# A bias folded into centred first-layer weights, through a constant 1 in the normalised row

## What was changed

The columns of W1 and Wg are centred: from each column its mean over the 512 rows is taken, and b1/512 is added to every element. The shift of the normalised row gets a constant 1. Since the normalised row has a mean of zero, the row plus 1, times the centred weights plus b1/512, is the old product plus b1. The sums of the columns come from four matmuls with a matrix of ones in step 0, two VectorE operations make the new weights from them, and only then are they split into halves. The bias is now broadcast to 128 partitions. The matmul of the bias in every tile is gone, and so are the two halves of the bias.

```diff
--- before.py
+++ after.py
@@ -1052,7 +1052,7 @@
         w1_raw, w2_raw = w.sb("w1_raw", [P, C, FG]), w.sb("w2_raw", [P, HC + 1, D])
         w1 = [w.sb(f"w1{i}", [P, C, FG], F32R) for i in "hl"]
         w2, w2_lo = w.sb("w2", [P, HC + 1, D], F32R), w.sb("w2_lo", [P, HC, D], F32R)
-        b1_raw, b1 = w.sb("b1_raw", [P, FG]), w.sb("b1", [P, FG], F32R)
+        b1_raw = w.sb("b1_raw", [P, FG])
         bp = w.sb("bp", [P, D], F32R)
         one_raw, one = w.sb("one_raw", [P, PT]), w.sb("one", [P, PT], F32R)
         expert = w.sb("expert", [PT, NE])
@@ -1084,7 +1084,8 @@
         one_set, w2_in = w.sem("one_set"), w.sem("w2_in")
         product_done, eps_set, eps_done = w.sem("product_done"), w.sem("eps_set"), w.sem("eps_done")
         eps = w.sb("eps", [PT, 1])
-        zeroed, expert_set, w_in, w_hi, w_lo, expert_done = (w.sem(n) for n in ("zeroed", "expert_set", "w_in", "w_hi", "w_lo", "expert_done"))
+        zeroed, expert_set, w_in, w_sum, w_centred, w_hi, w_lo, expert_done = (w.sem(n) for n in (
+            "zeroed", "expert_set", "w_in", "w_sum", "w_centred", "w_hi", "w_lo", "expert_done"))
         p_in, q_in, x_in, o_out = ([w.sem(f"{n}{i}") for i in range(2)] for n in ("p_in", "q_in", "x_in", "o_out"))
         relu_done, ss_done, floor_done, rnorm_done, h_done, xh_done = (w.sem(n) for n in (
             "relu_done", "ss_done", "floor_done", "rnorm_done", "h_done", "xh_done"))
@@ -1116,7 +1117,7 @@
             sp.dma_start(w1_raw[:, :, FE:FG], arg["L0_ffn_Wg"].rearrange("(c p) e -> p c e", p=P)).then_inc(w_in, 16)
             for e in range(NE):
                 sp.dma_start(w1_raw[:, :, e * HE:(e + 1) * HE], arg["L0_ffn_W1"][e].rearrange("(c p) f -> p c f", p=P)).then_inc(w_in, 16)
-            sp.dma_start(b1_raw[0:2 * S, 0:FE], arg["L0_ffn_b1"].rearrange("(o e) f -> o (e f)", o=1).partition_broadcast(2 * S)).then_inc(w_in, 16)
+            sp.dma_start(b1_raw[:, 0:FE], arg["L0_ffn_b1"].rearrange("(o e) f -> o (e f)", o=1).partition_broadcast(P)).then_inc(w_in, 16)
             w2_rows = arg["L0_ffn_W2"].rearrange("e f n -> (e f) n")
             sp.dma_start(w2_raw[:, 0:2, :], w2_rows.rearrange("(c p) n -> p c n", p=P)).then_inc(w2_in, 16)
             for i in range(3):
@@ -1184,7 +1185,7 @@
                     pool.tensor_tensor(product[:, :], mv[:, r, 0:1], rstd[:, r:r + 1], ALU.mult).then_inc(product_done, 1)
                     pool.wait_ge(product_done, n + 1)
                     alone(pool, w.pool_waited)
-                    pool.tensor_scalar(shift[:, r:r + 1], product[:, :], -1.0, None, ALU.mult).then_inc(shift_done, 1)
+                    pool.tensor_scalar(shift[:, r:r + 1], product[:, :], -1.0, 1.0, ALU.mult, ALU.add).then_inc(shift_done, 1)
 
                 n, jn = s + 1, (j + 1) % J
                 if ok(n):
@@ -1228,7 +1229,7 @@
                 if ok(n):
 
                     if isinstance(s, int) and s == U:
-                        pe.wait_ge(w_lo, 5)
+                        pe.wait_ge(w_lo, 4)
                     pe.wait_ge(ts_lo, 2 * (n + 1))
                     need(pe, res_done, n - 1)
                     for c in range(HC):
@@ -1253,18 +1254,22 @@
                     for c in range(HC + 1):
                         mm = pe.transpose(b_ts[:, c * PT:(c + 1) * PT], sh[:, jn, c * P:(c + 1) * P], k.ident[0:PT, 0:PT])
                     mm.then_inc(ts_full, 1)
+                if isinstance(s, int) and s == 0:
+                    pe.wait_ge(w_in, 16 * (NE + 2))
+                    for c in range(C):
+                        mm = pe.matmul(b_w1[:, 0:FG], k.ones[:, :], w1_raw[:, c, :], start=c == 0, stop=c == C - 1)
+                    mm.then_inc(w_sum, 1)
                 if isinstance(s, int) and s == 2:
-                    pe.wait_ge(w_lo, 3)
+                    pe.wait_ge(w_lo, 2)
                 n = s - 2
                 if ok(n):
 
                     pe.wait_ge(ty_lo, n + 1)
 
                     need(pe, gelu_done, n)
-                    pe.matmul(b_w1[0:PT, 0:FG], one[:, :], b1[:, :], start=True, stop=False)
                     for c in range(C):
                         part = slice(c * PT, (c + 1) * PT)
-                        mm = three(pe, b_w1[0:PT, 0:FG], yt[0][:, j % 2, part], yt[1][:, j % 2, part], w1[0][:, c, :], w1[1][:, c, :], False, c == C - 1)
+                        mm = three(pe, b_w1[0:PT, 0:FG], yt[0][:, j % 2, part], yt[1][:, j % 2, part], w1[0][:, c, :], w1[1][:, c, :], c == 0, c == C - 1)
                     mm.then_inc(hid_full, 1)
             steps(pe, body)
 
@@ -1276,8 +1281,7 @@
             act.activation(one[:, :], one_raw[:, :], ACT.Copy).then_inc(w_hi, 1)
 
             def hidden_weights():
-                act.wait_ge(w_in, 16 * (NE + 2))
-                act.activation(b1[:, :], b1_raw[:, :], ACT.Copy).then_inc(w_hi, 1)
+                act.wait_ge(w_centred, 2)
                 act.activation(w1[0][:, :, :], w1_raw[:, :, :], ACT.Copy).then_inc(w_hi, 1)
 
             def output_weights():
@@ -1354,12 +1358,16 @@
             dve.wait_ge(expert_done, 1)
 
             def hidden_weights():
+                dve.wait_ge(w_sum, 1)
+                dve.tensor_tensor(b1_raw[:, :], b1_raw[:, :], b_w1[:, 0:FG], ALU.subtract).then_inc(w_centred, 1)
+                dve.wait_ge(w_centred, 1)
+                dve.scalar_tensor_tensor(w1_raw[:, :, :], b1_raw[:, :].unsqueeze(1).broadcast_to([P, C, FG]), 1.0 / D, w1_raw[:, :, :],
+                                         ALU.mult, ALU.add).then_inc(w_centred, 1)
+                dve.wait_ge(w_hi, 3)
+                dve.tensor_tensor(w1[1][:, :, :], w1_raw[:, :, :], w1[0][:, :, :].bitcast(F32), ALU.subtract).then_inc(w_lo, 1)
+
+            def output_weights():
                 dve.wait_ge(w_hi, 4)
-                dve.tensor_tensor(b1[S:2 * S, :], b1_raw[S:2 * S, :], b1[S:2 * S, :].bitcast(F32), ALU.subtract).then_inc(w_lo, 1)
-                dve.tensor_tensor(w1[1][:, :, :], w1_raw[:, :, :], w1[0][:, :, :].bitcast(F32), ALU.subtract).then_inc(w_lo, 1)
-
-            def output_weights():
-                dve.wait_ge(w_hi, 5)
                 dve.tensor_tensor(w2_lo[:, :, :], w2_raw[:, 0:HC, :], w2[:, 0:HC, :].bitcast(F32), ALU.subtract).then_inc(w_lo, 1)
                 dve.tensor_tensor(w2[S:2 * S, HC, :], w2_raw[S:2 * S, HC, :], w2[S:2 * S, HC, :].bitcast(F32), ALU.subtract).then_inc(w_lo, 1)
 
```

More of the change, by code:

```diff
@@ L1356, in hidden_weights @@
             def hidden_weights():
-                dve.wait_ge(w_hi, 4)
-                dve.tensor_tensor(b1[S:2 * S, :], b1_raw[S:2 * S, :], b1[S:2 * S, :].bitcast(F32), ALU.subtract).then_inc(w_lo, 1)
+                dve.wait_ge(w_sum, 1)
[4 more added lines that the diff above has]
+                dve.wait_ge(w_hi, 3)
                 dve.tensor_tensor(w1[1][:, :, :], w1_raw[:, :, :], w1[0][:, :, :].bitcast(F32), ALU.subtract).then_inc(w_lo, 1)
             def output_weights():
-                dve.wait_ge(w_hi, 5)
+                dve.wait_ge(w_hi, 4)
                 dve.tensor_tensor(w2_lo[:, :, :], w2_raw[:, 0:HC, :], w2[:, 0:HC, :].bitcast(F32), ALU.subtract).then_inc(w_lo, 1)
```

## The computation

```python
D, E, H, K = 512, 8, 32, 2
xn = (x - mean(x)) / sqrt(var(x) + 1e-5)
gate = softmax(xn @ Wg);  top 2, renormalised -> scores
for e in range(E):
    h = gelu(xn @ W1[e] + b1[e], approximate=False)
    out = out + (h @ W2[e] + b2[e]) * scores[:, e:e+1]
x = x + out
```

## Baseline

| | |
|---|---|
| median of 3 runs | 2735.55 us (2734.63 to 2736.48) |
| profiled execution, its own time | 2734.78 us |
| its span in the profile | 2732.8 us |
| TensorE (PE) busy, whole span | 2533.7 us, 93% |
| VectorE (DVE) busy | 1675.4 us, 61% |
| GpSimd (POOL) busy | 1212.8 us, 44% |
| ScalarE (ACT) busy | 1063.1 us, 39% |
| granted TensorE clock, mean | 0.966 |

### One profiled run, no edit

The page is one execution under the profiler, slowest core; times in us unless marked ns, Lnnn a source line. Parts: engine busy times, 40 slices in busy tenths (PEclk is TensorE's granted clock), DMA queues, the critical chain, the costliest instruction groups (busy, mean ns, idle before and its releaser), DMA issues. The chain is left out here.

```text
span 2732.8 us, 46805 instructions
## 1 busy us (share of the span) xinstructions
PE 2533.7 (93%) x13418; PEld 2132.2 (78%) x13418; DVE 1675.4 (61%) x3948; ACT 1063.1 (39%) x2080; POOL 1212.8 (44%) x1584
## 2 busy tenths in 40 slices
PE   6999999999999999959699977999894999999997
PEld 5888888888888888848588865788683788888886
DVE  4554554555545545436455555555563999999997
ACT  2223233232232332324344433444343665556653
POOL 2444334343343433417222245222275666666662
PEclk9999999999999999979899988999997999999999
DMA  5222221122212232146677755777666444444441
GB/s 142 61 60 82 83 75 60 60 75 90 75 60 60 63 100 69 53 105 119 160 239 238 242 147 96 236 243 235 193 122 132 121 134 140 125 142 128 143 129 53
DMA packets 147023, 334.17 MB, mean 122 GB/s; under 512 B 61816, under 2 KB 61880, under 8 KB 144192
## 3 DMA queue, kind: packets, MB, share of 16 engines
q1 hardware_dynamic: 107264, 302.24, 36.5%
q0 software_dynamic: 39680, 31.02, 6.5%
HBM read 153.69 MB, written 179.25 MB: 122 GB/s over the span
## 5 line engine op out<-in xcount | busy, mean ns | idle before, releaser
L558 DVE SCALAR_TENSOR_TENSOR a_ztl<-a_ring,a_zb,a_zth 128x500 fp32r<-128x500 f32 x160 | 116.4, 737 | 347.9 <-ACT a_zth L471 347.9
L87 PE MATMUL l_pp<-w_self_h,l_hth 128*125 128x512 f32 x640 | 266.6, 417 | 0.5 <-DVE l_htl L870 0.5
L89 PE MATMUL a_ring<-a_xth,a_w_lo 128*128 128x500 f32 x640 | 254.4, 397 | 0.0
L89 PE MATMUL l_pp<-w_self_h,l_htl 128*125 128x512 f32 x640 | 253.9, 397 | 0.0
L87 PE MATMUL a_ring<-a_xth,a_w_hi 128*128 128x500 f32 x640 | 249.5, 390 | 4.2 <-issue 4.2
L88 PE MATMUL l_pp<-w_self_l,l_hth 128*125 128x512 f32 x640 | 253.1, 396 | 0.0
L88 PE MATMUL a_ring<-a_xtl,a_w_hi 128*128 128x500 f32 x640 | 249.2, 389 | 0.0
L875 DVE TENSOR_TENSOR l_pout<-l_pp,bias 125x512 f32<-125x512 f32 x160 | 110.7, 692 | 213.1 <-PE l_pp L89 213.1
L493 ACT ACTIVATE a_gz<-a_ring 125x256 f32<-125x256 f32 x320 | 122.5, 383 | 302.7 <-PE a_ring L89 302.5
L887 ACT ACTIVATE l_h<-l_pin,l_rnorm 125x512 f32<-125x512 f32 x160 | 115.7, 723 | 264.2 <-POOL l_rnorm L850 264.2
L848 POOL TENSOR_SCALAR l_floor<-l_ss 125x1 f32<-125x1 f32 x160 | 37.6, 235 | 394.7 <-DVE l_junk L862 394.7
(11 more groups left out here) (234 smaller groups left out, 7567.8 us busy)
## 6 DMA issues: line engine op xcount, KB each, us to landing
l_pin<-kept_p SPq DMA_DIRECT2D x80, 448.0 KB
kept_h<-l_h SPq DMA_DIRECT2D x80, 448.0 KB
kept_p<-l_pout SPq DMA_DIRECT2D x80, 448.0 KB
a_x<-in_x SPq DMA_DIRECT2D x20, 896.0 KB
kept_h<-a_xn SPq DMA_DIRECT2D x40, 448.0 KB
kept_p<-a_pout SPq DMA_DIRECT2D x40, 448.0 KB
kept_phi_q<-a_phq SPq DMA_DIRECT2D x40, 448.0 KB
d_pin<-kept_p SPq DMA_DIRECT2D x40, 448.0 KB
```

Of the source, the lines that this page charges most:

```text
L87: pe.matmul(out, a_hi, b_hi, start=first, stop=False)
L89: return pe.matmul(out, a_lo, b_hi, start=False, stop=last)
L558: dve.scalar_tensor_tensor(zt[1][:, m, :], ring[m][:, 0:GT], zb[:, i, m:m + 1], zt[0][:, m, :].bitcast(F32), ALU.add, ALU.subtract).then_i ...
```

## A guess before measuring

It took TensorE and VectorE both as near their limit in the last pass, VectorE's in-order chain with least slack. Sum: -6 (waits) - 1 (drain) + 4 (fill) = -3 us, giving 2732.5 us, range 2710 to 2739.

## On the chip

The kernel needs nearly the same time, 0.26% more.

| | before | changed |
|---|---|---|
| median | 2734.63 us | 2741.94 us |
| lowest to highest, 11 runs each | 2728.59 to 2738.82 | 2736.86 to 2743.47 |
| profiled execution, its own time | 2734.78 us | 2742.09 us |
| span in the profile | 2732.8 us | 2739.9 us |

The ratio is 1.0026, with a 95% interval of 1.0017 to 1.0034: 7 us slower. The page of the changed kernel shows where not to look and where to look: TensorE has 7 us less work than before (2533.7 us), and VectorE, which got two operations of 1.7 us in all and lost one of 0.4 us, has 12 us more (it had 1675.4 us).

A forecast was written before the change was run, and what follows sets the result against it.

The forecast's parts named there:

- the race: Last pass, GpSimd's d_xh against VectorE's d_qn: a longer shift flips one tile in four to short d_qn, 22 us off; one in four.
- The prediction's way to slower: The fill costs 5 us more than reckoned and waits return elsewhere, so VectorE gains nothing: 2742 us; slower 0.12.
- TensorE's term: Last pass: bias matmuls removed, 17 us of TensorE's stream; only VectorE's waits go, about 6 us, plus about 1 in the drain.
- The fill: Once, while the last pass fills: column-sum matmuls and two VectorE operations added, bias copy and subtraction gone; start delayed 4 us.

## Looking back

### Why the prediction was wrong

**The main cause.** The changed kernel is 7 us slower because GpSimd's shift, the small operation that writes -mean x rstd, got shorter with its second operation: 199 ns for 251. So d_xh, the large GpSimd addition behind it, starts 0.04 us ahead of a small VectorE operation (d_is_second, 32 columns) instead of in the same 0.01 us. In one tile of four this stretches d_is_second from 0.18 to 1.31 us, and it puts the 512-column VectorE operation behind it (d_qn) beside the next large GpSimd operation (d_weighted). That tile takes 9.78 us for 9.12. Put alone into the kernel before, as an addition of 0.0, the second operation makes it slower by 10 us (ratio 1.0037, 1.0023 to 1.0050); with the second operation alone taken out, the changed kernel is 2.4 us under the kernel before (0.9991, 0.9982 to 1.0000). By these ratios the second operation costs 10 us and the rest of the change gives 2.4 us: 7.7 us slower in all, and 7.1 (by the ratio, 7.3 by the medians) was measured.

**The step that failed** is the last term, the race between GpSimd's d_xh and VectorE's operations: which of them starts first. The prediction saw that this order decides whether VectorE's operations are short or long, and that one margin was 0.04 us. But it considered only that a second operation would lengthen the shift. It gave that one chance in four, on the faster side, and in the sum itself the race stood at nothing: "VectorE keeps all its work per tile". The shift got 52 ns shorter, and d_is_second, which had no margin on that side, took 20.2 us more over the pass; the kernel lost 10 us by it. No row showed the sign of the change in the shift's length, so both sides had to be priced.

The prediction's way to slower, a fill 5 us dearer and no gain for VectorE, was put at 2742 us, and the changed kernel took 2741.94. That is luck: it is not what happened.

**The mechanism of the race** was right, its size was not. The forecast was that one tile in four flips to the short d_qn, 22 us off. A small extra GpSimd operation that delays d_xh flipped nearly all the long ones: d_qn takes 0.68 instead of 1.80 us where d_xh starts 0.05 us behind it, and 3 of 80 are long where 37 were. (The mean of 1.19 us that the prediction gives for d_qn before is 1.175 over the pass; nothing hangs on it.) Over the pass that is 36.7 us less of d_qn. Yet the kernel took 2720.1 us, 12 us under the kernel before (0.9953, 0.9940 to 0.9967) and about 10 under the changed kernel with one operation in the shift. Another small VectorE operation, d_chosen, was caught in its turn (22.0 us in all, 3.6 with one operation in the shift), and VectorE waited 12.8 us in 500 for TensorE, 3.6 with one operation in the shift.

**TensorE's term.** That "the end takes only what VectorE waits for" held: leaving out the bias matmul alone freed up to 17 us of TensorE's stream and gave 3.6 us (0.9987, 0.9978 to 0.9996). The forecast was 7. The sum had taken VectorE's wait for TensorE to fall from 5.5 us in 500 to zero, but with the matmul alone left out it fell to 3.0: of 13 waits in the middle of the pass 4 stayed, one of them 1.6 us long.

**The fill** was forecast at 4 us. Two kernels show it, both without the bias matmul and with one operation in the shift, one with the new fill (0.9991) and one with the old (0.9987): it cost 1 us by the ratios and nothing by the medians, and the intervals overlap. The timeline of the changed kernel's fill (start, duration, engine):

```profile
2096.32 1.94 PE L1260 MATMUL d_b_w<-d_w_raw,ones 128*128 128x264 f32 x8
...
2098.30 0.43 DVE L1362 TENSOR_TENSOR d_b_raw<-d_b_raw,d_b_w 128x264 f32<-128x264 f32 x1
...
2098.76 1.26 DVE L1364 SCALAR_TENSOR_TENSOR d_w_raw<-d_b_raw,d_w_raw 128x1056 f32<-128x1056 f32 x1
...
2100.05 1.09 ACT L1285 ACTIVATE d_w1h<-d_w_raw 128x1056 fp32r<-128x1056 f32 x1 [4.17 <-DVE d_w_raw L1364]
...
2101.17 1.68 DVE L1367 TENSOR_TENSOR d_w1l<-d_w_raw,d_w1h 128x1056 fp32r<-128x1056 f32 x1 [1.15 <-ACT d_w1h L1285]
```

The column sums take 1.8 us on TensorE (from 2096.32 to its next matmul at 2098.09), near the 2 us of the estimate, and the rest is as long as reckoned, but for the last subtraction, 1.68 us beside a GpSimd operation instead of 1.26. The last half of the weights is ready at 2102.85, 4.6 us behind the end of the first aggregate, where it was 1.75 us behind it before. So this chain is 2.8 us longer. Little of it reached the end: from the first d_qn of the pass to the aggregate of the ninth tile the changed kernel with one operation in the shift needs 70.9 us, and the kernel before without the matmul 70.3. In the fill TensorE waits for a normalised row anyway. This wait was 5.10 us before and 4.92 in the changed kernel, but 3.92 with one operation in the shift, where the fill is the same: it differs by 1 us between kernels that fill alike. That part of the delay went into such waits is possible, but no run singles it out.

### What to carry to other kernels

Where GpSimd and VectorE both run large operations on SBUF, print the start of each against the other's, and for every small change on either engine ask what happens when its start moves by 50 ns either way; an operation that starts just behind the other engine's can take until that one has ended, however small it is. A change of duration whose sign no row shows has to be priced on both sides. And if such an order is settled by chance, it is worth trying to settle it on purpose: one small extra GpSimd operation gave about 20 us here against the changed kernel, and the matmul that the change removed 3.6. Afterwards look where the next collision is: here it moved to d_chosen.

### What the runs showed of the hardware

- A GpSimd tensor_scalar on 125x1 with two operations and two constants took 199 ns on average, with one operation 251. The next GpSimd instruction started 0.15 us behind the start of the first kind and 0.20 us behind that of the second, in most of the 80 tiles. The difference showed in the kernel before and in the changed one alike when only this was altered.
- VectorE and GpSimd hold each other up for whole operations. d_qn, with two inputs in SBUF, takes 0.69 us where it starts before d_xh and 1.80 started 0.10 us behind it; d_xh takes 1.29 us where it starts first and 1.80 started 0.05 us behind d_qn. VectorE's d_den, a reduction of 512 columns, takes 0.67 us right beside d_weighted in every kernel. The Trainium skill, "SBUF — State Buffer", section "SBUF: two separate sides", says that the two engines share a pair of ports under an exclusive lock that whichever starts first keeps for its whole instruction; for a VectorE instruction with two inputs in SBUF this is so against a GpSimd one that reads SBUF. These numbers agree with it, those of d_is_second most of all: 32 columns, two inputs in SBUF, held for 1.1 us because it came 0.04 us too late.
- The delay is passed on. An operation let go at the end of one GpSimd operation starts beside the next GpSimd operation: in the changed kernel d_qn started at 2477.77, d_weighted at 2477.76, and d_qn took 1.83 us.
